# Two other banks for the last block groups, an earlier start of the second dense half, zero products and a split gate in the front

### Which function is being tuned?

```python
ga = (2 * (ga >= 0) - 1) * jnp.maximum(jnp.abs(ga), 0.25)      # and gb likewise
h = _layernorm(x) * (1 + ca) + sa
x = x + ga * mixer(h)              # x_t = A_bar * x_{t-1} + B u_t, a scan over all tokens
h = _layernorm(x) * (1 + cb) + sb
probs = sigmoid(h @ router_w.T + expert_bias)
top_w, top_idx = top_k(probs, 8)   # normalised, times 2.5, spread into combine[t, e]
routed = sum over e of (silu(h @ w_gate[e].T) * combine[t, e]) @ w_down[e].T
x = x + gb * (routed + shared(h))
```

### What does the change do?

At the seam, `yg_bank` puts the second product of block group 34 in bank 3 (the inner bank of group 33, by then read) and that of group 35 in bank 2, so that banks 0 and 1 are done with after group 32. Between `block_down(33)` and `block_down(34)` TensorE issues `inner` of pair 45 into banks 0 and 1. `block_down(35)` waits for the copy of group 33. ScalarE's activation of pair 45 moves ahead of the store of group 34 and the copy of group 35. SP loads the combine weights of pairs 45, 46, 47 behind groups 26, 31 and 34.

In the front, VectorE's list has `normalise_1(1)` and `modulation` ahead of `stats_1(2)`, and the gate is split: `mixer_gate` makes ga's 128 columns alone, and `ffn_gate` the other 131, from the copy in SBUF, after the first dense turn. TensorE multiplies nine zeros in place of seven, and two, two and three more between the stages of its list, into bank 5.

```diff
--- before.py
+++ after.py
@@ -77,7 +77,7 @@
 
 O_BC, O_BD, O_EB = 0, 128, 256
 
-WARM_UP = 7
+WARM_UP = 9
 EARLY_ROWS = 32
 HI_BY_ACT = 1
 SEND_FIRST, SEND_MORE = 4, 5
@@ -319,6 +319,11 @@
         B_Z = [4, 5, 3]
         B_YG = [0, 1, 2]
 
+        def yg_bank(n):
+
+            last = SH_GROUPS + XGROUPS - 1
+            return {last - 1: B_Z[(last - 2) % ZB], last: B_YG[2]}.get(n, B_YG[n % ZB])
+
         cols_loaded = sem("cols_loaded")
         rows_loaded = sem("rows_loaded")
         logdt_loaded = sem("logdt_loaded")
@@ -565,9 +570,9 @@
                 if over < EXTRA_GROUPS and AT_OVER[over - WOG] <= n:
                     load_extra(over)
                     over += 1
-                if n in (26, 28, 30):
+                if n in (26, 31, 34):
                     sp.wait_ge(yg_done, SH_GROUPS + n + 1)
-                    pair = (26, 30, 28).index(n)
+                    pair = (26, 31, 34).index(n)
                     load_combine(first + pair, pair, True)
             assert over == EXTRA_GROUPS
 
@@ -920,7 +925,7 @@
                 act.wait_ge(yg_done, SH_GROUPS + m + 1)
                 if m >= YST:
                     act.wait_ge(y_stored[m % YST], 16 * (m // YST))
-                act.activation(y_stage(m), ps[:, B_YG[(SH_GROUPS + m) % ZB], :], ACT.Copy).then_inc(y_kept, 1)
+                act.activation(y_stage(m), ps[:, yg_bank(SH_GROUPS + m), :], ACT.Copy).then_inc(y_kept, 1)
 
             def store_y(m):
 
@@ -941,12 +946,13 @@
             for m in range(XGROUPS):
                 if m + 2 < XGROUPS:
                     block_silu(m + 2)
+                if m == XGROUPS - 1:
+                    silu(BODY * (DRAIN_TURN + 1), 0)
                 if m > 0:
                     store_y(m - 1)
                 keep_y(m)
             store_y(XGROUPS - 1)
 
-            silu(BODY * (DRAIN_TURN + 1), 0)
             def scale_back(n):
 
                 q, k = back_at(n)
@@ -1035,18 +1041,24 @@
                 dve.tensor_scalar(cb_p1[:, :], ps[:, B_MOD, M_COL[CB]:M_COL[CB] + 1], 1.0, None, ALU.add
                                   ).then_inc(mod_ready, 1)
 
+            def gate_of(m, c, done):
+
+                dve.scalar_tensor_tensor(out=mod_abs[:, c], in0=m, scalar=-1.0, in1=mod[:, c],
+                                         op0=ALU.mult, op1=ALU.max).then_inc(mod_read, 1)
+                dve.tensor_scalar(mod_sgn[:, c], m, 0.0, 2.0, ALU.is_ge, ALU.mult).then_inc(mod_read, 1)
+                dve.wait_ge(mod_read, done + 1)
+                dve.tensor_scalar(mod_mag[:, c], mod_abs[:, c], GATE_FLOOR, None, ALU.max).then_inc(mod_read, 1)
+                dve.wait_ge(mod_read, done + 3)
+                dve.scalar_tensor_tensor(out=mod_gate[:, c], in0=mod_sgn[:, c], scalar=-1.0,
+                                         in1=mod_mag[:, c], op0=ALU.add, op1=ALU.mult).then_inc(mod_read, 1)
+
+            def ffn_gate():
+
+                gate_of(mod[:, H:M_ALL], slice(H, M_ALL), 5)
+
             def mixer_gate():
-                m = ps[:, B_MOD, 0:M_ALL]
-
                 dve.wait_ge(mod_ready, 1)
-                dve.scalar_tensor_tensor(out=mod_abs[:, :], in0=m, scalar=-1.0, in1=mod[:, :],
-                                         op0=ALU.mult, op1=ALU.max).then_inc(mod_read, 1)
-                dve.tensor_scalar(mod_sgn[:, :], m, 0.0, 2.0, ALU.is_ge, ALU.mult).then_inc(mod_read, 1)
-                dve.wait_ge(mod_read, 1)
-                dve.tensor_scalar(mod_mag[:, :], mod_abs[:, :], GATE_FLOOR, None, ALU.max).then_inc(mod_read, 1)
-                dve.wait_ge(mod_read, 3)
-                dve.scalar_tensor_tensor(out=mod_gate[:, :], in0=mod_sgn[:, :], scalar=-1.0,
-                                         in1=mod_mag[:, :], op0=ALU.add, op1=ALU.mult).then_inc(mod_read, 1)
+                gate_of(ps[:, B_MOD, 0:H], slice(0, H), 0)
                 dve.wait_ge(rows_loaded, 16)
                 dve.tensor_tensor(bias_sum[:, :], rows_sb[:, O_BC:O_BC + H], rows_sb[:, O_BD:O_BD + H],
                                   ALU.add).then_inc(mod_read, 1)
@@ -1175,7 +1187,7 @@
 
             for stage, n in (
                     (stats_1, 0), (silu_columns, None), (stats_1, 1), (time_step, None), (normalise_1, 0),
-                    (modulation_1, None), (stats_1, 2), (normalise_1, 1), (modulation, None),
+                    (modulation_1, None), (normalise_1, 1), (modulation, None), (stats_1, 2),
                     (mixer_gate, None), (scan, 0), (normalise_1, 2), (stats_1, 3), (add_mixer, 0),
                     (scan, 1), (stats_2, 0), (normalise_1, 3), (scan, 2), (add_mixer, 1), (stats_2, 1),
                     (bias_lo, None), (add_mixer, 2), (stats_2, 2), (scan, 3), (top_eight, 0), (select, 0),
@@ -1282,6 +1294,7 @@
                     dve.tensor_copy(tab_oi[:, :], tab_out[:, :]).then_inc(tab_made, 1)
 
             turn(0, False, False)
+            ffn_gate()
             with dve.Fori(1, DRAIN_TURN - 1) as i:
                 turn(i, False, False)
             for n in range(2 * BODY):
@@ -1422,10 +1435,14 @@
 
 
             pe.wait_ge(consts_set, 7)
-            for _ in range(WARM_UP):
-                pe.matmul(ps[:, B_MOD, :], zeros_r[:, :],
-                          zeros_r[:, :].rearrange("p (a n) -> p a n", a=1).to_broadcast((P, GT, P)),
-                          start=True, stop=True)
+            def keep_busy(count):
+
+                for _ in range(count):
+                    pe.matmul(ps[:, B_LOGIT + 1, :], zeros_r[:, :],
+                              zeros_r[:, :].rearrange("p (a n) -> p a n", a=1).to_broadcast((P, GT, P)),
+                              start=True, stop=True)
+
+            keep_busy(WARM_UP)
 
             def modulation():
 
@@ -1599,8 +1616,8 @@
                 inner(j, j)
 
             for stage, n in (
-                    (modulation, None), (turn_1, 0), (project_b, 0), (turn_1, 1), (project_b, 1),
-                    (project_y, 0), (turn_1, 2), (project_b, 2), (project_y, 1), (turn_1, 3),
+                    (modulation, None), (turn_1, 0), (keep_busy, 2), (project_b, 0), (turn_1, 1), (keep_busy, 2),
+                    (project_b, 1), (keep_busy, 3), (project_y, 0), (turn_1, 2), (project_b, 2), (project_y, 1), (turn_1, 3),
                     (project_y, 2), (turn_2, 0), (project_b, 3), (route, 0), (turn_2, 1), (project_y, 3),
                     (route, 1), (turn_2, 2), (turn_combine, 0), (route, 2), (first_inner, 0), (turn_2, 3),
                     (route, 3), (turn_combine, 1), (first_inner, 1), (first_inner, 2), (count, None)):
@@ -1704,7 +1721,9 @@
             def block_down(m):
 
                 n = SH_GROUPS + m
-                if m >= ZB:
+                if m == XGROUPS - 1:
+                    pe.wait_ge(y_kept, m - 1)
+                elif m >= ZB:
                     pe.wait_ge(y_kept, m - ZB + 1)
                 full, over = STEPS[m]
                 for b in range(BLK):
@@ -1714,7 +1733,7 @@
                         down = w_raw[:, s, cols]
                     else:
                         down = w_extra(over, b)[:, P:2 * P]
-                    last = pe.matmul(ps[:, B_YG[n % ZB], b * P:(b + 1) * P],
+                    last = pe.matmul(ps[:, yg_bank(n), b * P:(b + 1) * P],
                                      g_blk[:, n % ZB, b * P:(b + 1) * P], down, start=True, stop=True)
                 last.then_inc(yg_done, 1)
 
@@ -1730,11 +1749,13 @@
                 if m + 2 < XGROUPS:
                     block_inner(m + 2)
                 block_down(m)
+                if m == XGROUPS - ZB:
+                    pe.wait_ge(y_kept, m)
+                    pe.wait_ge(w_split, WG * (DRAIN_TURN + 1) + 1)
+                    inner(0, 0)
 
             pe.wait_ge(y_kept, XGROUPS)
-            for k in range(LEAD):
-                if k == 0:
-                    pe.wait_ge(w_split, WG * (DRAIN_TURN + 1) + 1)
+            for k in range(1, LEAD):
                 inner(k, k)
 
             with pe.Fori(DRAIN_TURN + 1, TURNS - 1) as i:
```

### What does the profiler show before the change?

The page is one execution under the profiler, slowest core; times in us unless marked ns, Lnnn a source line. Parts: engine busy times, 40 slices in busy tenths (PEclk is TensorE's granted clock), DMA queues, the critical chain, the costliest instruction groups (busy, mean ns, idle before and its releaser), DMA issues.

```text
span 418.7 us, 6422 instructions
## 1 busy us (share of the span) xinstructions
PE 365.3 (87%) x1875; PEld 294.1 (70%) x1875; DVE 340.8 (81%) x716; ACT 274.7 (66%) x387; POOL 228.3 (55%) x251
## 2 busy tenths in 40 slices
PE   5588677999999999999889979877799899999882
PEld 4277566788886877785688979876577677766661
DVE  4898969888878899985869968873379988998885
ACT  3227854678877777675835536553578998898781
POOL 3578505788887777714991000000418888888850
PEclk9569999999999999999989969999799999999998
DMA  7900057899997877794658999999598999989752
GB/s 214 351 2 2 9 167 202 229 278 283 274 270 224 233 225 215 218 249 156 205 156 231 343 356 315 359 329 291 144 219 197 213 213 218 207 207 208 193 141 76
DMA packets 66673, 90.23 MB, mean 215 GB/s; under 512 B 8274, under 2 KB 47378, under 8 KB 66644
## 3 DMA queue, kind: packets, MB, share of 16 engines
q1 hardware_dynamic: 43396, 72.05, 61.8%
q0 software_dynamic: 4096, 8.40, 8.2%
q10 hardware_dynamic: 19152, 9.44, 7.6%
HBM read 74.52 MB, written 15.34 MB: 215 GB/s over the span
## 4 chain that ended last, share of the span: by engine, by line
PE 33%; DVE 18%; DMA 17%; POOL 15%; issue 7%; ACT 6%; SPq 4%; ACTq 0%; DVEq 0%
PE ps L1554 12%; POOL arena L723 11%; DMA arena<-combine_scratch 7%; PE ps L1567 5%; DVE ps L1111 5%; PE ps L1700 5%; PE ps L1717 4%; POOL w_lo L685 4%; DVE g_lo L1117 4%; PE ps L1576 3%; DMA expert_rows<-work 3%; DMA x_sb<-x 2%; ACT ps L843 2%; SPq L534 2%; DVE arena L1075 1%
## 5 line engine op out<-in xcount | busy, mean ns | idle before, releaser
L723 POOL DMA_INDIRECT arena<-expert_rows,y_idx x64 | 63.7, 995 | 94.2 <-DMA expert_rows<-proj_sb 76.3
L843 ACT ACTIVATE ps<-ps 128x1024 f32<-128x1024 f32 x80 | 80.7, 1008 | 38.4 <-PE ps L1554 36.7
L1117 DVE TENSOR_TENSOR g_lo<-ps,g_hi 128x1024 fp32r<-128x1024 f32 x81 | 98.3, 1215 | 1.3 <-ACT g_hi L856 1.3
L856 ACT ACTIVATE g_hi<-ps 128x1024 fp32r<-128x1024 f32 x81 | 82.5, 1019 | 11.7 <-DVE ps L1111 11.7
L715 POOL DMA_INDIRECT dispatched<-xn,row_idx x64 | 61.9, 968 | 35.1 <-DVE row_idx L1174 18.1
L685 POOL TENSOR_TENSOR w_lo<-w_raw,w_hi 128x384 fp32r<-128x384 f32 x52 | 52.3, 1025 | 29.3 <-ACT w_hi L873 29.1
L1111 DVE TENSOR_TENSOR ps<-ps,arena 128x1024 f32<-128x1024 f32 x44 | 54.2, 1231 | 17.0 <-ACT ps L843 10.2
L1554 PE MATMUL ps<-h_hi,w_hi 128*128 128x512 f32 x162 | 54.4, 417 | 11.9 <-DVE g_lo L1117 7.3
L1567 PE MATMUL ps<-g_hi,w_hi 128*128 128x512 f32 x162 | 51.0, 396 | 3.7 <-ACT g_hi L856 3.7
L1576 PE MATMUL ps<-g_lo,w_hi 128*128 128x512 f32 x162 | 51.1, 397 | 1.2 <-DVE g_lo L1117 1.2
L1554 PE MATMUL ps<-h_lo,w_hi 128*128 128x512 f32 x162 | 51.8, 401 | 0.0
(11 more groups left out here) (221 smaller groups left out, 598.9 us busy)
## 6 DMA issues: line engine op xcount, KB each, us to landing
arena<-combine_scratch SPq DMA_DIRECT2D x88, 256.0 KB, 4.1
w_raw<-experts SPq DMA_DIRECT2D x35, 384.0 KB, 6.2
h2T<-combine_scratch SPq DMA_DIRECT2D x48, 256.0 KB, 5.1
xn<-combine_scratch SPq DMA_DIRECT2D x24, 256.0 KB
arena<-experts SPq DMA_DIRECT2D x36, 128.0 KB, 3.9
expert_rows<-work ACTq DMA_DIRECT2D x18, 256.0 KB, 5.2
h2T<-experts SPq DMA_DIRECT2D x20, 128.0 KB, 3.6
expert_rows<-wmod_sb ACTq DMA_DIRECT2D x9, 256.0 KB, 5.6
```

What stands on the lines that cost most here:

```text
L723: pool.indirect_dma_start(out=y_back(n, n + 1), out_offset=None, in_=y_rows[:, :], in_offset=bass.IndirectOffsetOnAxis(ap=y_idx[:, q, k:k ...
L843: act.activation(slot(z), slot(z), ACT.Silu).then_inc(silu_done, 1)
L856: act.activation(g_hi[:, k % RING, :].rearrange("p (b n) -> p b n", b=2), slot(z), ACT.Copy).then_inc(hi_ready, 1)
L1117: dve.tensor_tensor(g_lo[:, k % RING, :].rearrange("p (b n) -> p b n", b=2), slot(z), g_hi[:, k % RING, :].bitcast(F32).rearrange("p (b n) ...
```

### What were the times without the change?

| | us |
|---|---|
| three runs | 420.68, 423.02, 423.54 |
| median | 423.02 |
| profiled execution | 420.65 |
| its span, first to last instruction | 418.7 |
| TensorE busy | 365.3 (87%) |
| VectorE busy | 340.8 (81%) |
| ScalarE busy | 274.7 (66%) |
| GpSimd busy | 228.3 (55%) |

### Did it help?

Run time went down by 1.2%.

The changed kernel took 419.06 us (median of 12 runs, 413.36 to 422.38) and the kernel before, run beside it, 422.33 (12 runs, 419.05 to 423.71). The ratio is 0.9884, with a 95% interval of 0.984 to 0.9929. A second series gave 417.92 (12 runs) against 421.43, ratio 0.9928 [0.9884, 0.9972]. So the change is worth 3 to 5 us. The prediction was 417.4.

What follows compares the result with a forecast made beforehand. The second dense half was taken as set by GpSimd, whose start hangs on group 18's split. Seam -4.8, front -1.1, gate +0.3 sum to -5.6 us: 417.4 from 423.02; 8-in-10 range 413.4 to 421.2.

Steps and rivals of the forecast that it cites:

- The seam: Block groups to second dense half: pair 45 ahead of blocks 34 and 35, later loads; split 4.8 us earlier, reaching the end.
- rival 2: Seam: store not freed, block 33 still leaves at 291.5; gain only 3.0 to 1.8, time 419.2 to 420.4; chance 0.15.
- rival 1: Seam: clock falls in TensorE's remaining gap (291.4 to 293.1), pair 46 takes 2.57; gain 3.6, time 418.6; chance 0.17.
- rivals 4 and 5: Stores, not group 18, set GpSimd's start: seam gives nothing, 422.2, chance 0.08; or loses by loads ahead, 426.6, chance 0.03.
- The front: First stage: VectorE's new order and split gate, still taking turns with GpSimd's passes, gain 1.1 us (0.66 at half clock).
- Rival 3: Front: turns with GpSimd don't bind VectorE's small passes; mixer's sum at 19.15, gain 5.1, time 413.4; chance 0.10.
- The second part of the gate: After the first dense turn: four 131-column VectorE passes cost 0.3 us, bounds 0 and 3.6.
- The zeros: TensorE's front: extra products of zeros cost 0 us, at most 3.0 if their cover is gone.

Runs made afterwards that it cites:

- loads back: Changed kernel with the loads of pairs 45 to 47 issued behind blocks 26, 28 and 30 as before; 419.33 us, 0.9943 against the kernel before.
- split late: Changed kernel with GpSimd's two passes over weight group 0 moved behind those over h; 414.81 and 415.34 us, 0.986 and 0.985 against the kernel before.

### Why was the prediction right, point by point?

**The time.** Forecast: 5.6 us off 423.02. Twelve runs put the kernel before at 422.33, and the gain was 3.3 and 3.5 by the medians, 4.9 and 3.0 by the ratios. So the forecast gain was too large in both series, and part of the nearness of 417.4 to 419.06 and 417.92 is the luck of a base taken 0.7 too high.

**The seam.** Predicted from block 33's product (288.1) to the split of group 18 (308.3): 20.2 us, 4.8 less than before. Measured 20.45 and 19.74, 3.5 to 5.2 less than the two traces of before. The seam alone made the kernel 4.0 us faster [1.8, 6.3]. The mechanism was right in each step but one: it is not always block 33's copy that the stores hold. Where the loads were out of the way it was block 28's store that was late, by 2.11 at block 32's copy, or none. So rival 2 is out: in neither trace does block 33's copy wait for a store. Which of the parts, the banks or the loads, would do without the other is half known: the loads moved alone, with the old banks, were not run.

**The clock in the gap** (rival 1). The gap ahead of pair 46 was 1.22, not 1.7, and the clock stayed at 2.4 GHz in both traces. With the loads back and two gaps it fell to 1.2. So this rival is what the one trace with the loads in their old places shows.

**The stores and GpSimd** (rivals 4 and 5). Predicted: fetches from 296.5, done 4.5 us ahead of the split. Measured idle time ahead of the split: 3.20 and 3.28. The last store was slower than before: from its issue at 295.97 to the first fetch at 300.80 is 4.83, against 3.11 in the earlier trace rows, and with the loads back 3.66 (295.49 to 299.15); the store itself landed after 4.0, 2.3 and 2.8. The loads that were moved out of one store's way are now in another's, as the Trainium skill's rule, "DMA: Bandwidth & Descriptors", section "Queues, rings and completion order", had it: engines take turns between queues. The cover was wide enough.

**The front.** Predicted: 1.1, by turns with GpSimd. The turns are there, in the predicted order and nearly the predicted lengths: from GpSimd's first weight pass (13.50) to the end of the normalisation (18.41 + 1.99) it is 6.90, 7.34 were counted (14.41 to 21.75), and before it was 7.84. Rival 3 is out: the small pass wd_g is held nearly as long as GpSimd's pass (1.91 in place of 0.28), so the Trainium skill's rule, "SBUF — State Buffer", section "Who interferes with whom", agrees with this trace as to wide passes. At the mixer's sum the term was a little small: counted from the late landing of x that the prediction took, the new order gains 1.67 (12.43 less 10.76). With an early x it gains less, 0.74 and 1.37 against the second trace of before. What the prediction had no reason for is that this reaches the end. It asked what the seam's gain passes on its way, but not what the front's does: two stages lie behind it that vary by more than 5 us each. Alone the front gave 0.9986 [0.9921, 1.0051], from 3.3 us faster to 2.2 slower, so that neither 0 nor 1.1 is excluded. This is the term of the sum that the runs don't bear out.

**The second part of the gate.** Predicted +0.3; nothing of it is seen, though no run measures it alone. Its four passes, 0.96 in all, lie behind the first dense turn, and VectorE has waits for ScalarE on both sides of them (0.44 at 87.03, 0.60 at 95.50), so its slack can take them in:

```profile
89.30 0.34 DVE L1046 SCALAR_TENSOR_TENSOR mod_abs<-mod 128x131 f32<-128x131 f32 x1
89.57 0.22 DVE L1048 TENSOR_SCALAR mod_sgn<-mod 128x131 f32<-128x131 f32 x1
89.70 0.21 DVE L1050 TENSOR_SCALAR mod_mag<-mod_abs 128x131 f32<-128x131 f32 x1
89.95 0.29 DVE L1052 SCALAR_TENSOR_TENSOR mod_gate<-mod_sgn,mod_mag 128x131 f32<-128x131 f32 x1
...
95.50 1.23 DVE L1123 TENSOR_TENSOR ps<-ps,arena 128x1024 f32<-128x1024 f32 x1 [0.60 <-ACT ps L848]
```

**The zeros.** Predicted 0, and too small to tell: 0.52 at the mixer's sum in single traces, nothing at pair 0.

### What stays open

The block stage took 71.7 to 77.3 us in the thirteen traces that store everything, with no relation to a part of the change that these runs could show. From the end of pair 0 to the first block's copy it is 154.4 to 161.1. There VectorE waits for combine weights, between 100 and 172 us, 3.69 and 3.33 in the two traces of before, 1.55 with the front only, 3.69 in the first of split late, and not at all in the two of the changed kernel. Either stage can hide the front, or make up one; why they vary is open. So is whether GpSimd's later passes over group 0 gain anything at the end, and how, when a similar lead at pair 0 did not.

### What carries over to other kernels?

Ask of each gain which stage it passes next: a gain ahead of a stage that varies by more than the gain is worth nothing until it is measured, while one right ahead of the stage that sets the end (here the split that GpSimd waits for) arrives: 3.5 to 5.2 in the traces, 4.0 [1.8, 6.3] in the time. When a program has waits on transfers near its start, read a second trace before a price is put on an idle stretch there: VectorE's pass over the third group of x stood at 11.83 in one trace of the same kernel and at 10.02 in the other. And where VectorE is the busy engine, look for GpSimd's long SBUF passes beside it that nobody needs yet, and move them: here the mixer's sum came 1.9 to 2.7 us earlier.

### What was not expected of the hardware?

Not every GpSimd pass holds VectorE. The pass rstd, 128x4 elements, ran from 12.52 to 13.53, and VectorE's passes with two inputs in SBUF at 13.00, 13.21 and 13.41 took 0.28 to 0.29 beside it; the pass over 128x768 elements that followed held the next one for 1.6 us (1.91 in place of 0.28). The rows of that stretch are GpSimd's

```profile
12.52 1.01 POOL L638 TENSOR_TENSOR rstd<-ve,neg_half 128x4 f32<-128x4 f32 x1 [3.09 <-DVE ve L1004]
```

and VectorE's at 13.41 and 13.61 shown above. The Trainium skill's "SBUF — State Buffer", section "Who interferes with whom", speaks of the whole instruction; here that is so for the wide passes and not for this one.

Leaving out three quarters of the stores, some 7 MB, in a stage whose DMA share was above 1.0 from 230 to 290 us, left it at 70.4 us in the one trace taken, 1.3 under the shortest of the other thirteen and 3 to 5 under the changed kernel's two.
